# Spreading a batch's expert combination over an attention step and over three engines

**Profile.** How to read it: one execution, slowest core, us unless ns; L and a number is a source line. 1 busy time by engine, 2 the same in 40 slices (tenths; PEclk the granted TensorE clock), 3 DMA queues, 4 the chain that set the end, 5 groups by cost and what they waited for, 6 DMA issues and landing times.

```text
span 898.3 us, 23238 instructions
## 1 busy us (share of the span) xinstructions
PE 701.1 (78%) x6142; PEld 470.0 (52%) x6142; DVE 664.1 (74%) x1976; ACT 577.2 (64%) x1313; POOL 546.0 (61%) x895
## 2 busy tenths in 40 slices
PE   3268999998899999899998798888987886667500
PEld 1025555655556666556665465566654555556400
DVE  5378989999998888888878867777888863344343
ACT  1227888887778888778887666676875775433400
POOL 8112336666566655555677666656776766677775
PEclk8569999999999999999999989899999999787855
DMA  2644555645566666567788656666665544779942
GB/s 72 165 106 119 129 144 141 167 131 151 150 155 171 181 183 187 151 175 179 188 202 209 169 158 161 171 161 158 187 175 155 165 134 125 213 220 280 299 128 76
DMA packets 189568, 147.98 MB, mean 165 GB/s; under 512 B 20612, under 2 KB 173924, under 8 KB 189444
## 3 DMA queue, kind: packets, MB, share of 16 engines
q1 hardware_dynamic: 119876, 98.18, 42.1%
q10 hardware_dynamic: 61376, 31.53, 12.4%
q0 software_dynamic: 8192, 16.79, 6.7%
HBM read 84.91 MB, written 60.95 MB: 162 GB/s over the span
## 4 chain that ended last, share of the span: by engine, by line
PE 38%; DVE 20%; DMA 11%; issue 11%; POOL 7%; ACT 5%; SPq 4%; ACTq 2%; DVEq 0%; POOLq 0%
PE mx_ps L1674 8%; PE st_ps L1709 7%; DVE negmax L1301 6%; POOL yg L817 5%; PE st_ps L1815 5%; PE o_ps L1723 4%; PE misc L1655 3%; DMA k_aug<-k_d 3%; DMA yg<-ys_d,gidx 3%; DMA mod_o<-mod_d 3%; PE misc L1732 2%; ACT pr L1000 2%; PE misc L1663 2%; PE st_ps L1801 2%; PE misc L1749 1%
## 5 line engine op out<-in xcount | busy, mean ns | idle before, releaser
L1301 DVE TENSOR_REDUCE negmax<-mx_ps 128x2 f32<-128x512 f32 x512 | 340.2, 686 | 54.1 <-PE mx_ps L1674 52.5
L1000 ACT ACTIVATE pr<-st_ps 128x512 f32<-128x512 f32 x512 | 289.9, 596 | 71.8 <-PE st_ps L1709 65.9
L1674 PE MATMUL mx_ps<-k_aug,q_aug 126*128 126x256 bf16 x1024 | 200.1, 280 | 58.4 <-DVE negmax L1301 37.5
L1709 PE MATMUL st_ps<-q_aug,k_aug 128*128 128x256 bf16 x1024 | 180.2, 278 | 13.2 <-ACT xsT L1036 8.7
L802 POOL DMA_INDIRECT xs_d<-h,slot x128 | 129.0, 1007 | 65.9 <-DVE slot L1404 40.2
L1674 PEld LDWEIGHTS mx_ps<-k_aug,q_aug 126*128 126x128 bf16 x1024 | 80.1, 99 | 151.8 <-issue 144.9
L817 POOL DMA_INDIRECT yg<-ys_d,gidx x128 | 125.3, 979 | 36.6 <-issue 32.5
L1723 PE MATMUL o_ps<-pr,v_aug 128*32 128x256 f32 x2048 | 137.0, 385 | 1.8 <-ACT oT L1006 1.3
L1709 PEld LDWEIGHTS st_ps<-q_aug,k_aug 128*128 128x128 bf16 x1024 | 98.7, 102 | 47.7 <-issue 32.5
L1723 PEld LDWEIGHTS o_ps<-pr,v_aug 128*32 128x32 f32 x2048 | 54.8, 109 | 50.5 <-issue 29.3
L681 POOL TENSOR_TENSOR qn<-qkvg,rstd 128x256 f32<-128x256 f32 x64 | 39.2, 636 | 65.8 <-DVE rstd L1226 65.0
(11 more groups left out here) (156 smaller groups left out, 1223.0 us busy)
## 6 DMA issues: line engine op xcount, KB each, us to landing
ys_d<-ys_sb ACTq DMA_DIRECT2D x72, 256.0 KB
xs_sb<-xs_d SPq DMA_DIRECT2D x228, 64.0 KB
q_aug<-q_d SPq DMA_DIRECT2D x64, 192.0 KB
mod_o<-mod_d SPq DMA_DIRECT2D x32, 256.0 KB
bias_p<-bias_d SPq DMA_DIRECT2D x32, 200.0 KB, 4.5
q_d<-parts SPq DMA_DIRECT2D x32, 192.0 KB, 2.2
k_d<-parts SPq DMA_DIRECT2D x32, 192.0 KB, 2.4
k_aug<-k_d SPq DMA_DIRECT2D x64, 96.0 KB
```

The lines of the kernel that those rows point to most:

```text
L1000: nc.scalar.activation(pr[:, h % PR], st_ps[score_bank(b, h)][:], ACT.Exp, scale=SCALE).then_inc(exp_d, 1)
L1301: v.tensor_reduce(negmax[:, :, h], mx_ps[h % 2][:], AX.X, ALU.max, negate=True).then_inc(mx_d, 1)
L1674: last = t_.matmul(mx_ps[h % 2][:, qc], q_aug[b.par][0:MROW, h, qc * P:(qc + 1) * P], k_aug[b.par][0:MROW, h, :], start=True, stop=True)
L1709: last = t_.matmul(st_ps[score_bank(b, h)][:, kc], k_aug[b.par][:, h, kc * P:(kc + 1) * P], q_aug[b.par][:, h, :], start=True, stop=True)
```

**Starting point.**

| what | us |
|---|---|
| median of 3 runs | 900.83 |
| lowest and highest run | 897.3, 907.28 |
| the profiled execution's own time | 900.43 |
| span of that execution | 898.3 |
| busy: PE, VectorE (DVE), ScalarE (ACT), GpSimd (POOL) | 701.1, 664.1, 577.2, 546.0 |
| `combine` on DVE, mean of one instruction: `yw` L1483, `yc` L1487, `yb` L1490, `of` L1493 | 0.290, 0.347, 0.431, 0.429 |
| start of the square sums (L1283, once a step, ahead of `combine`), steps without a combination | 400.95, 422.90, 444.22, 465.35, 486.71 |
| the same, steps with one | 486.71, 512.01, 539.53, 564.70, 591.02, 615.39, 639.94 |
| the same, a step without and then a step with one | 639.94, 661.29, 685.94 |

**Computes.**

```python
h = _layernorm(x) * (1 + ca) + sa
x = x + ga * attention(h)                  # 16 heads of 8, q and k RMS-normalised, gated output
h = _layernorm(x) * (1 + cb) + sb
rw = softmax(h @ router_w.T)               # 32 experts
vals, idx = top_k(rw, 2)
# out_flat[t] = sum over the token's two experts e: vals * (h[t] @ W[e])
x = x + gb * out_flat                      # gb: 128 numbers for each batch
```

**Modification.**

`combine(b)` is cut into four parts, for the 11 attention steps only. ScalarE computes `yw`, the first expert's row times its weight, one half ahead of `exp_head(b3, 2)` and one ahead of `exp_head(b3, 3)`, at the beginning of the step. VectorE adds the second expert's row (`yc`) after `max_head(b2, 5)` and after `denominator(b4, 0)`. GpSimd multiplies by the gate (`yb`) after `chosen(b6)`. VectorE adds the residual (`of`) ahead of `max_head(b2, 15)`. In the drain and in the tail VectorE does all four parts in one place, as before. One semaphore becomes three.

```diff
@@ -53,7 +53,6 @@
 XB = 4
 YB = 4
 FB = 4
-MIX = 2 * TB + 1
 REGION = UR + NT * max(hi - lo for lo, hi in zip(CUTS, CUTS[1:]))
 ROWS_E = E * REGION
 TABLE_STEPS = 10
@@ -391,7 +390,7 @@
         look = sem("look")
         yg_ld = [sem(f"yg_ld{i}") for i in range(FB)]
         f_ld = [sem(f"f_ld{i}") for i in range(FB)]
-        mix_d, of_d = sem("mix_d"), sem("of_d")
+        yw_d, yc_d, yb_d, of_d = (sem(n) for n in ("yw_d", "yc_d", "yb_d", "of_d"))
         out_st = [sem(f"out_st{i}") for i in range(FB)]
 
         def score_bank(b, h):
@@ -810,7 +809,7 @@
                     for i in range(YB):
                         gp.wait_ge(yt_st[i], 16 * groups_until(chunk.base + chunk.groups, i))
                 if ks[0] == 0:
-                    wait(gp, mix_d, MIX * (n - FB) + 2 * TB)
+                    wait(gp, yc_d, TB * (n - FB + 1))
                 gp.nop(nofuse=True)
                 for k in ks:
                     pair = n * TOPK * TB + k
@@ -822,6 +821,19 @@
 
                 if combined_in(s) is not None:
                     gather(combined_in(s), ks)
+
+            def gated_sum(b):
+                i = b % FB
+                wait(gp, yc_d, TB * (b + 1))
+                wait(gp, f_ld[i], 32 * (b // FB + 1))
+                wait(gp, of_d, b)
+                gp.nop(nofuse=True)
+                nc.gpsimd.tensor_tensor(yb[:], yc[:], gb_f[:, i].unsqueeze(1).broadcast_to([P, TB, P]), ALU.mult).then_inc(yb_d, 1)
+
+            def combine_in(s, part):
+
+                if combined_in(s - 1) is not None:
+                    part(combined_in(s - 1))
 
             def attention_step(s, ahead, b0, b1, b2, b3, b4, b5, b6, b7, b8):
 
@@ -835,6 +847,7 @@
                 scale_wqkv(b0)
                 gather_in(s, 2)
                 chosen(b6)
+                combine_in(s, gated_sum)
                 scale_ln2(b5)
                 keep_index(b6)
                 chosen_ranks(b6)
@@ -1081,9 +1094,24 @@
                 if i < len(groups_of(s)):
                     store_group(GROUPS_IN[s][0], *groups_of(s)[i])
 
+            def first_weighted(b, t):
+                i, pair = b % FB, b * (TOPK * TB) + t
+                if t == 0:
+                    wait(act, p_d, b + 1)
+                    wait(act, yg_ld[i], 64 * (b // FB + 1))
+                    wait(act, yc_d, TB * b)
+                nc.scalar.activation(yw[:, t], yg[:, i, t], ACT.Copy, scale=p_all[:, pair:pair + 1]).then_inc(yw_d, 1)
+
+            def combine_in(s, part):
+
+                if combined_in(s - 1) is not None:
+                    part(combined_in(s - 1))
+
             def attention_step(s, ahead, b0, b1, b2, b3, b4, b5, b6, b7, b8):
 
+                combine_in(s, lambda b: first_weighted(b, 0))
                 exp_head(b3, 2)
+                combine_in(s, lambda b: first_weighted(b, 1))
                 exp_head(b3, 3)
                 high_part(b1)
                 group_back(s - 1, 1)
@@ -1473,24 +1501,53 @@
                     if 0 <= s - (chunk.end - 4) < 4:
                         look_up(chunk, s - (chunk.end - 4))
 
-            def combine(b):
+            def first_weighted(b, t):
+                i, pair = b % FB, b * (TOPK * TB) + t
+                if t == 0:
+                    wait(dve, p_d, b + 1)
+                    wait(dve, yg_ld[i], 64 * (b // FB + 1))
+                    wait(dve, yc_d, TB * b)
+                    wait(dve, yw_d, TB * b)
+                v.tensor_scalar(yw[:, t], yg[:, i, t], p_all[:, pair:pair + 1], None, ALU.mult).then_inc(yw_d, 1)
+
+            def second_weighted(b, t):
+                i, pair = b % FB, b * (TOPK * TB) + TB + t
+                if t == 0:
+                    wait(dve, yb_d, b)
+                    wait(dve, yg_ld[i], 64 * (b // FB + 1))
+                wait(dve, yw_d, TB * b + t + 1)
+                v.scalar_tensor_tensor(yc[:, t], yg[:, i, TB + t], p_all[:, pair:pair + 1], yw[:, t],
+                                       ALU.mult, ALU.add).then_inc(yc_d, 1)
+
+            def gated_sum(b):
                 i = b % FB
-                wait(dve, p_d, b + 1)
-                wait(dve, yg_ld[i], 64 * (b // FB + 1))
+                wait(dve, yc_d, TB * (b + 1))
                 wait(dve, f_ld[i], 32 * (b // FB + 1))
-                for t in range(TB):
-                    pair = b * (TOPK * TB) + t
-                    v.tensor_scalar(yw[:, t], yg[:, i, t], p_all[:, pair:pair + 1], None, ALU.mult).then_inc(mix_d, 1)
-                for t in range(TB):
-                    pair = b * (TOPK * TB) + TB + t
-                    wait(dve, mix_d, MIX * b + t + 1)
-                    v.scalar_tensor_tensor(yc[:, t], yg[:, i, TB + t], p_all[:, pair:pair + 1], yw[:, t],
-                                           ALU.mult, ALU.add).then_inc(mix_d, 1)
-                wait(dve, mix_d, MIX * b + 2 * TB)
-                v.tensor_tensor(yb[:], yc[:], gb_f[:, i].unsqueeze(1).broadcast_to([P, TB, P]), ALU.mult).then_inc(mix_d, 1)
-                wait(dve, mix_d, MIX * (b + 1))
+                wait(dve, yb_d, b)
+                wait(dve, of_d, b)
+                v.tensor_tensor(yb[:], yc[:], gb_f[:, i].unsqueeze(1).broadcast_to([P, TB, P]), ALU.mult).then_inc(yb_d, 1)
+
+            def block_out(b):
+                i = b % FB
+                wait(dve, yb_d, b + 1)
+                wait(dve, f_ld[i], 32 * (b // FB + 1))
                 wait(dve, out_st[i], 16 * (b // FB))
                 v.tensor_tensor(of[:, i], yb[:], x1_f[:, i], ALU.add).then_inc(of_d, 1)
+
+            def combine(b):
+                for t in range(TB):
+                    first_weighted(b, t)
+                for t in range(TB):
+                    second_weighted(b, t)
+                gated_sum(b)
+                block_out(b)
+
+            def combine_in(s, *parts):
+
+                b = combined_in(s - 1)
+                if b is not None:
+                    for part in parts:
+                        part(b)
 
             def attention_step(s, ahead, b0, b1, b2, b3, b4, b5, b6, b7, b8):
 
@@ -1498,12 +1555,14 @@
                 top_logits(b6)
                 max_head(b2, 5)
                 table_in(s, 0)
+                combine_in(s, lambda b: second_weighted(b, 0))
                 max_head(b2, 6)
                 table_in(s, 1)
                 rest_part(b1)
                 max_head(b2, 7)
                 table_in(s, 2)
                 denominator(b4, 0)
+                combine_in(s, lambda b: second_weighted(b, 1))
                 max_head(b2, 8)
                 table_in(s, 3)
                 top_experts(b6)
@@ -1526,6 +1585,7 @@
                 max_head(b2, 14)
                 table_in(s, 9)
                 add_counts(b6)
+                combine_in(s, block_out)
                 max_head(b2, 15)
                 residual(b4)
                 router_sum(b8)
@@ -1537,8 +1597,6 @@
                 norms_aggregate(ahead, b0, b4)
                 square_sums(b0)
                 look_up_in(s)
-                if combined_in(s - 1) is not None:
-                    combine(combined_in(s - 1))
                 max_head(b1, 0)
                 max_head(b1, 1)
                 norms_newton_a(ahead, b0, b4)
```

**Estimate beforehand.** PE sets the pace, with waits passing to VectorE once a step. Seven full steps at 2.3 us (16 us) and four late ones at 1.2 us (5 us) give 900.8 - 21 = 880 us, range 871 to 892 us.

**Outcome.** Faster: a run takes 2.7% less time than it did.

| | before | after |
|---|---|---|
| median, us | 901.29 (10 runs) | 878.34 (10 runs) |
| lowest to highest | 897.3 to 908.06 | 874.01 to 879.72 |
| the profiled execution's own time | 900.43 | 883.7 |
| span of that execution | 898.3 | 881.8 |
| busy: PE, VectorE, ScalarE, GpSimd | 701.1, 664.1, 577.2, 546.0 | 692.9, 657.2, 581.5, 551.8 |

The ratio of the times is 0.9731, 95% interval 0.97 to 0.9761: the changed kernel is about 23 us faster by the medians.

A forecast was written before the change was run, and what follows sets the result against it.

The forecast's parts named there:

- empties that place: Ahead of the first two row maxima, where VectorE's whole combination stood and PE idled 1.82 us: the change clears it.
- The price of a step: Steps with a combination: 24.5 us against 21.4 without, so about 3.1 us each, more than its own 2.1 us of VectorE.
- What is given back in a step: Per full step: 0.4 us lost to ScalarE's weighting and 0.4 us to VectorE's parts, about 2.3 us kept.
- the seven full steps: Seven of the eleven steps with a combination: 2.3 us gained in each, 16 us together.
- four steps with a lookup beside the combination: Four of the eleven steps still hold a lookup in the old combination's place; 1.2 us was taken there.
- The late steps: Last four combinations, with fewer batches in flight and PE less pressed: 1.2 us gained each, 5 us together.
- unchanged and simply earlier: Drain and tail, after the attention steps: no change in them, they only start earlier.
- The way to the other side: Start of ScalarE's step: a late last gather holds up exponentials and PE by 3.5 us a step, about 905 us; slower 0.04.

**Why the prediction was right.**

The forecast was 880 us, within 871 to 892 us; measured were 878.34 us against 901.29 us before.

**Main cause.** VectorE did its combination, 2.1 us in one go, while PE stood with both maxima banks full, so nearly all of it came back as a wait of PE. Cut into pieces that stand between row maxima, the same work costs PE little. This is VectorE and then PE behind batch 5's combination in the kernel before; PE's last work ahead of its wait ends at 616.81 us:

```profile
615.97 0.47 DVE L1483 TENSOR_SCALAR yw<-yg,p_all 128x128 f32<-128x128 f32 x2
616.35 0.61 DVE L1487 SCALAR_TENSOR_TENSOR yc<-yg,p_all,yw 128x128 f32<-128x128 f32 x2
617.00 0.42 DVE L1490 TENSOR_TENSOR yb<-yc,gb_f 128x256 f32<-128x256 f32 x1
617.46 0.42 DVE L1493 TENSOR_TENSOR of<-yb,x_f 128x256 f32<-128x256 f32 x1
617.80 1.28 DVE L1301 TENSOR_REDUCE negmax<-mx_ps 128x2 f32<-128x512 f32 x2
```

```profile
615.33 0.38 PE L1674 MATMUL mx_ps<-k_aug,q_aug 126*128 126x256 bf16 x2
615.74 1.07 PE L1723 MATMUL o_ps<-pr,v_aug 128*32 128x256 f32 x16
618.63 0.38 PE L1674 MATMUL mx_ps<-k_aug,q_aug 126*128 126x256 bf16 x2 [1.82 <-DVE negmax L1301]
```

Three runs show the cause. With the combination spread but all of it left on VectorE the kernel took 882.5 us (ratio 0.9767, interval 0.9726 to 0.9808), so 21 of the 23 us come from the spreading alone. With the combination kept as one block but moved between two other row maxima it took 904.7 us (ratio 1.0021, interval 0.9985 to 1.0058), and PE idled 1.67 us in the new place. With the block left in its old place and only the weighting taken out of it, which shortens it to 1.55 us, the kernel took 894.6 us (ratio 0.9898, interval 0.9857 to 0.9939). So the prediction's words that the change "empties that place" name only half of it: neither the three engines nor the emptied place gives the gain without the breaking up. The Trainium skill, "PSUM — Partial Sum Buffer", section "Engine vs sequencer instructions", says that the queues of ScalarE, VectorE and GpSimd are strictly first in, first out, and that matmuls start and complete in program order. The trace agrees: PE, whose probability product ahead of it was done, sat for 1.82 us and ran its later matmuls only behind the score that waited, and VectorE ran the four parts of the combination ahead of a row maximum whose scores had been there since 615.25 us.

**The price of a step: right where no lookup stands ahead of the combination.** A step is the stretch from one start of VectorE's square sums to the next. The prediction said that a combination costs 3.1 us a step, not its own 2.1 us, because PE's clock falls after the wait. In the kernel before, the step whose combination had neither a lookup ahead of it nor a unit table in it took 24.5 us against 21.4 without a combination; with a lookup ahead it was 24.4 to 27.5 us. In the changed kernel the steps with a combination and without a unit table take 21.3 to 22.0 us, but for one of 22.7, and one without a combination 21.9 us. With PE kept busy by repeated matmuls during the old block the granted clock of that step was 1.00 instead of 0.93 and the step took 23.36 us instead of 24.50: of the 3.1 us, 1.1 us are the clock; the other 2 us are the wait, with whatever the repeated matmuls cost themselves. In the whole kernel that run was 3.8 us faster (ratio 0.9958, interval 0.9934 to 0.9982). The clock did not fall behind every such wait. Behind batch 6's combination PE waited as long (1.83 us), and yet the granted clock of that step was 1.00:

```profile
661.29:685.94 24.65, 20.11 (x186) 13.02 (x185) 21.82 (x67) 17.11 (x40) 16.32 (x27) 1.00 0.63 166
```

The two levels of the clock are 1.2 and 2.4 GHz; 0.72 over the six microseconds behind batch 5's wait is a mean of both. The Trainium skill, "TensorE: Matmul & The Clock Gate", section "HAM oscillation — how this bites in real kernels", describes matmul loops that wait for data in every round and start each next round at the lower clock. The trace agrees in part, with VectorE in the role of the DMA: 0.72 of full clock behind one wait of 1.8 us, but 1.00 behind another.

**What is given back in a step: sized wrong.** The prediction gave back 0.4 us for ScalarE and 0.4 us for VectorE's parts and so kept 2.3 us a step. ScalarE's operation was sized well (0.40 us measured, 0.44 assumed), but next to nothing was given back: five of the six steps with a combination and no unit table are no longer than the one without a combination, to within 0.2 us. Between the ends of steps 22 and 31 the profiled executions took 220.6 us before and 199.2 us after, 21.4 us less, where the sum had 16 us for the seven full steps. The prediction had also counted four steps with a lookup beside the combination; the schedule has eight, steps 24 to 27 and 31 to 34. The prediction took less for them, and the early ones were among the dearest before (27.52 and 26.32 us) and gained most.

**The late steps: sized wrong, the other way.** The prediction had 1.2 us for each of the last four combinations, 4.8 us in all. The start of the residual addition, once a step, tells how far the changed kernel was ahead: 19.7 us in step 31, 22.8 us in step 32, 23.9 us in step 33, then 21.4 us in step 34 and 21.3 us in step 35, so only 1.6 us came from these steps. (At the end of step 22, ahead of all combinations, the changed kernel's profiled execution was 1.7 us behind; that is why 21.4 us gained make a lead of 19.7 us.) The stretch up to the residual of step 34 took 20.9 us at a granted clock of 0.84, against 18.3 us at 1.00 before; why is open. The two errors of size cancelled, and that the total, 21 us forecast and 23 us measured, came out closer than its terms is luck.

**The tail: not quite "unchanged and simply earlier".** In the profiled execution of the changed kernel the first gather of batch 25 waited 2.9 us for the last expert rows to reach memory, and the lead shrank from 21.3 to 16.6 us. With the combination spread over VectorE alone that gather waited 0.3 us, with the block in the other place 3.3 us and with PE kept busy 3.2 us. That profiled execution of the changed kernel (883.7 us) lies above all ten timed runs (highest 879.72), and what part of the timed runs had the wait is not known.

**The way to the other side: did not happen.** It was feared that ScalarE would stand still for the last gather. None of its 22 weightings had idle time put ahead of it, nor had any of GpSimd's 11 gate products. The DMA engines, at 0.96 busy behind the wait before, were between 0.74 and 0.96 in the same place after.

**What to carry to other kernels.**

An engine that frees buffers for the engine that sets the pace should not do a long piece of other work in one go. Compare its longest stretch without freeing a buffer with what the buffers and the other work queued on the pacing engine cover. In the middle of the row maxima two banks covered pieces of up to about 1 us and not one of 2.1 us. At the end of a step VectorE frees no bank for 5.5 us even without a combination, here from the end of one row maximum to the start of the next:

```profile
634.30 0.68 DVE L1301 TENSOR_REDUCE negmax<-mx_ps 128x2 f32<-128x512 f32 x1
...
640.51 1.28 DVE L1301 TENSOR_REDUCE negmax<-mx_ps 128x2 f32<-128x512 f32 x2
```

PE has projections and products of its own to do there and then waits only 0.22 us; with the combination on top the stretch is 7.4 us and PE waits 1.82 us. So a place where the slack is already used up takes nothing more. Before moving work to another engine, try to break it up where it is; that was almost nine tenths of this gain. And price a wait of TensorE by comparing whole steps with and without it, since the matmuls behind it can run at the lower clock (0.72 of full clock over six microseconds here).

**What the runs showed of the hardware that had not been expected.**

VectorE's residual addition `of`, two inputs of 128x256, took 0.42 to 0.47 us in its old place and about twice that in its new one, where GpSimd does a product with two inputs at the same time. The timeline of both in the changed kernel:

```profile
573.99 0.73 POOL L743 TENSOR_TENSOR h<-h2a,mod_o 128x256 f32<-128x256 f32 x1
...
574.11 0.89 DVE L1535 TENSOR_TENSOR of<-yb,x_f 128x256 f32<-128x256 f32 x1
```

In 9 of the 11 steps it took 0.89 to 0.98 us, and the same in the run with everything on VectorE (0.98 us at 593.66, beside the same GpSimd product at 593.63), so it is the place and not the split that does it. One `yc` of 0.35 us took 1.19 us beside a GpSimd instruction of 1.16 us. The Trainium skill, "GPSIMD Engine Reference", section "1. Specifications", states that GpSimd shares its SBUF interfaces with VectorE, with contention for VectorE instructions that have two SBUF inputs; the trace agrees, with a factor of about two. It cost the kernel nothing that shows here: one row maximum later VectorE waits for PE again, 0.17 us ahead of the residual in this step. That contention is the cause was not tested by a run of its own.
